# Edge counts written instead of added, counted by DVE in the first layer, and 25 dense buckets instead of 23

### What does this kernel compute?

```python
# x: (6250, 256); src, dst: (100000,), sorted by dst; all float32 or int32
x = x + graph_layer(layernorm(x))                 # weighted sum of 100000 gathered rows, then two products
x = x + mixture_of_experts(layernorm(x))          # 8 experts, top 2, 256 -> 1024 -> 256
h = layernorm(x)
for i in range(3):                                # the three passes
    g = h @ W[i]
    msg = g[row] * norm[:, None]                  # row, col: the edges and one self loop for each node
    g = segment_sum(msg, col, num_segments=6250) + b[i]
    h = relu(layernorm(g) * gamma[i] + beta[i])
x = x + h
x = x + slice_attention(layernorm(x))
```

### What does the change do?

The first two passes take 25 dense buckets instead of 23, so 392 tiles of edges go into A instead of 360, and those passes gather 390 tiles instead of 422. END stays at 754, and the third pass stays as it was. The scatter has no addition, and no scatter waits for another. What it writes is the count: DVE compares the key (dst, src) of each edge with the 64 after it and the 64 before it, four shifts at a time, in 16 steps of four operations within the first layer. An edge with an equal one ahead of it is sent to a cell of its own outside the buckets in use. SyncE loads each part of the lists with 64 more entries at either side.

```diff
@@ -75,7 +75,7 @@
 EP = -(-ET // GP)
 RG = 24
 MAXDEG = 64
-CHAINS = 4
+CHAINS = 2
 PC = 7
 PT = NT // PC
 AB = 4
@@ -83,7 +83,8 @@
 AHEAD_MM = 40
 EARLY = (10, 33)
 LATE = 42
-PLACED = 8
+PLACED = 1
+SEEN, SHIFTS = 64, 4
 SLACK = 12
 LANES, DOUBTS, ASIDE = 6, 21, 5
 SHIFT = 10
@@ -141,8 +142,8 @@
     return sum(1 for i in range(min(tiles, k // Q * Q + Q)) if i % ring // Q == x)
 
 
-WIDE, NARROW = Pass(23, 754, 3, 10, AHEAD_MM, 0), Pass(21, 734, 7, 14, AHEAD_MM, 0)
-PASSES = {1: Pass(23, 754, 3, 10, 0, 9), 2: WIDE, 3: NARROW}
+WIDE, NARROW = Pass(25, 754, 3, 10, AHEAD_MM, 0), Pass(21, 734, 7, 14, AHEAD_MM, 0)
+PASSES = {1: Pass(25, 754, 3, 10, 0, 9), 2: WIDE, 3: NARROW}
 F, TD, FN, TM = WIDE.F, WIDE.TD, NARROW.F, NARROW.TD
 ED = TD * P
 GM = ET - TM
@@ -1035,7 +1036,8 @@
             t8=sb("t8_r", [P, TG, 8], F32, ctx), i8=sb("i8_r", [P, TG, 8], U32, ctx),
             dsd=sb("dsd_r", [P, NT], F32, ctx), zero=sb("zero_r", [P, PC, P], BF16, ctx), bank=[pb(f"bank_r{k}", ctx) for k in range(8)],
         )
-        d.update(src=sb("src_d", [P, TD], I32, ctx), dst=sb("dst_d", [P, TD], I32, ctx), ints=sb("ints_d", [P, 4, TD], I32, ctx),
+        d.update(src=sb("src_d", [P, TD + 2 * SEEN], I32, ctx), dst=sb("dst_d", [P, TD + 2 * SEEN], I32, ctx),
+                 key=sb("key_d", [P, TD + 2 * SEEN], F32, ctx), equal=sb("equal_d", [P, SHIFTS * (TD + SEEN)], BF16, ctx), s_eq=sem("d_eq"), aside=sb("aside_d", [P, TD], F32, ctx), ints=sb("ints_d", [P, 4, TD], I32, ctx),
                  parts=sb("parts_d", [P, 3, TD], F32, ctx), flag=sb("flag_d", [P, 2], F32, ctx))
         b.update(both=sb("both_r", [P, KD, 2 * D], F32, ctx), bias=sb("bias_r", [P, D], F32, ctx),
                  xa=b["u1"][:, TAIL:2 * TAIL, :], gt=sb("gt_r", [P, TAIL, 2 * D], F32, ctx))
@@ -1140,7 +1142,12 @@
 def route_sync(sp, ins, dram, moe, b, d, q):
 
     for name in ("src", "dst"):
-        sp.dma_start(d[name][:, :], ins[name][0:ED].rearrange("(p n) -> p n", p=P)).then_inc(d["s_ed"], 16)
+        a = ins[name]
+        sp.dma_start(d[name][:, SEEN:SEEN + TD], a[0:ED].rearrange("(p n) -> p n", p=P)).then_inc(d["s_ed"], 16)
+        sp.dma_start(d[name][1:P, 0:SEEN], a[TD - SEEN:ED - SEEN].rearrange("(p n) -> p n", n=TD)[:, 0:SEEN]).then_inc(d["s_ed"], 16)
+        sp.dma_start(d[name][0:P - 1, SEEN + TD:], a[TD:ED].rearrange("(p n) -> p n", n=TD)[:, 0:SEEN]).then_inc(d["s_ed"], 16)
+        sp.dma_start(d[name][0:1, 0:SEEN], a[E - SEEN:E].rearrange("(p n) -> p n", p=1)).then_inc(d["s_ed"], 16)
+        sp.dma_start(d[name][P - 1:P, SEEN + TD:], a[0:SEEN].rearrange("(p n) -> p n", p=1)).then_inc(d["s_ed"], 16)
     sp.dma_start(b["wr"][:, :, :], ins["L0_ffn_Wr"].rearrange("(k p) e -> p k e", p=P)).then_inc(q["w"], 16)
     sp.dma_start(b["br"][:, :], ins["L0_ffn_br"].rearrange("(o e) -> o e", o=1).to_broadcast([P, NE])).then_inc(q["w"], 16)
     for e in range(NE):
@@ -1198,6 +1205,7 @@
 
         @block.gpsimd
         def _(g):
+            numbers(nc, d)
             run_pool(nc, c, r, g)
 
         @block.tensor
@@ -1415,7 +1423,13 @@
                 elif u == 30:
                     kept(i)
                 if i == LAG and u == 12:
-                    dense_places(v, c, d)
+                    edge_cells(v, c, d)
+                if i == LAG + 1 and u == 12:
+                    edge_keys(v, d)
+                if LAG + 2 <= i < LAG + 2 + SEEN // SHIFTS and 12 <= u < 16:
+                    edge_counts(v, d, i - LAG - 2, u - 12)
+                if i == LAG + 2 + SEEN // SHIFTS and u == 12:
+                    dense_places(v, d, COUNTED)
 
             v.memset(r["rows"][:, :, D:AW], 1.0).then_inc(q["ones"], 1)
             v.memset(b["zero"][:, :, :], 0.0).then_inc(q["zero"], 1)
...
@@ -1771,13 +1792,11 @@
 
     k, x = n // CHAINS, n % CHAINS
     col = x * (TD // CHAINS) + k
-    if k == 0:
+    if n == 0:
         g.wait_ge(d["s_ix"], PLACED)
-    else:
-        g.wait_ge(d["s_acc"][x], 16 * k)
     nc.gpsimd.indirect_dma_start(
         out=dram["A"][:, :], out_offset=bass.IndirectOffsetOnAxis(ap=d["place"][:, col:col + 1], axis=0),
-        in_=d["one"][:, col:col + 1], in_offset=None, compute_op=ALU.add).then_inc(d["s_acc"][x], 16)
+        in_=d["one"][:, col:col + 1], in_offset=None).then_inc(d["s_acc"][x], 16)
 
 
 def block_of(b):
@@ -1942,34 +1961,105 @@
                 g.wait_ge(s_st[b % 2], 16 * halves_before(b, 2))
 
 
-def dense_places(v, c, d):
-
-
-    ints, parts, flag, s_ed, s_ix = d["ints"], d["parts"], d["flag"], d["s_ed"], d["s_ix"]
-    v.memset(d["one"][:, :], 1.0)
-    v.tensor_copy(flag[:, 0:1], c["apart"][:, :]).then_inc(s_ix, 1)
-    v.wait_ge(s_ix, 1)
-    v.tensor_scalar(flag[:, 1:2], flag[:, 0:1], float(F * P), None, ALU.mult).then_inc(s_ix, 1)
-    v.wait_ge(s_ix, 2)
-    v.wait_ge(s_ed, 32)
-    v.tensor_scalar(ints[:, 0, :], d["src"][:, :], 7, None, ALU.arith_shift_right)
-    v.tensor_scalar(ints[:, 1, :], d["src"][:, :], P - 1, None, ALU.bitwise_and)
-    v.tensor_scalar(ints[:, 2, :], d["dst"][:, :], flag[:, 1:2], float(F * P), ALU.max, ALU.min).then_inc(s_ix, 1)
-    v.wait_ge(s_ix, 3)
+def numbers(nc, d):
+    nc.gpsimd.iota(d["aside"][:, :], [[1, TD]], base=0, channel_multiplier=TD,
+                   allow_small_or_imprecise_dtypes=True).then_inc(d["s_ed"], 16)
+
+
+def edge_cells(v, c, d):
+
+
+    ints, parts, flag, s_eq = d["ints"], d["parts"], d["flag"], d["s_eq"]
+    src, dst = (d[name][:, SEEN:SEEN + TD] for name in ("src", "dst"))
+    v.tensor_copy(flag[:, 0:1], c["apart"][:, :]).then_inc(s_eq, 1)
+    v.wait_ge(s_eq, 1)
+    v.tensor_scalar(flag[:, 1:2], flag[:, 0:1], float(F * P), None, ALU.mult).then_inc(s_eq, 1)
+    v.wait_ge(s_eq, 2)
+    v.wait_ge(d["s_ed"], 176)
+    v.tensor_scalar(ints[:, 0, :], src, 7, None, ALU.arith_shift_right)
+    v.tensor_scalar(ints[:, 1, :], src, P - 1, None, ALU.bitwise_and)
+    v.tensor_scalar(ints[:, 2, :], dst, flag[:, 1:2], float(F * P), ALU.max, ALU.min).then_inc(s_eq, 1)
+    v.wait_ge(s_eq, 3)
     v.tensor_copy(parts[:, 0:2, :], ints[:, 0:2, :])
-    v.tensor_scalar(d["place"][:, :], ints[:, 2, :], 7, BUCKET, ALU.arith_shift_right, ALU.logical_shift_left)
-    v.tensor_scalar(ints[:, 3, :], ints[:, 2, :], P - 1, None, ALU.bitwise_and).then_inc(s_ix, 1)
-    v.wait_ge(s_ix, 4)
-    v.tensor_copy(parts[:, 2, :], ints[:, 3, :])
+    v.tensor_scalar(ints[:, 3, :], ints[:, 2, :], 7, None, ALU.arith_shift_right).then_inc(s_eq, 1)
+    v.wait_ge(s_eq, 4)
+    v.tensor_scalar(ints[:, 0, :], ints[:, 2, :], P - 1, None, ALU.bitwise_and)
+    v.tensor_copy(d["place"][:, :].bitcast(F32), ints[:, 3, :])
     v.scalar_tensor_tensor(out=parts[:, 0, :], in0=parts[:, 1, :], scalar=float(NT), in1=parts[:, 0, :],
-                           op0=ALU.mult, op1=ALU.add).then_inc(s_ix, 1)
-    v.wait_ge(s_ix, 5)
+                           op0=ALU.mult, op1=ALU.add).then_inc(s_eq, 1)
+    v.wait_ge(s_eq, 5)
+    v.tensor_copy(parts[:, 2, :], ints[:, 0, :]).then_inc(s_eq, 1)
+    v.wait_ge(s_eq, 6)
     v.scalar_tensor_tensor(out=parts[:, 0, :], in0=parts[:, 0, :], scalar=float(P), in1=parts[:, 2, :],
-                           op0=ALU.mult, op1=ALU.add).then_inc(s_ix, 1)
-    v.wait_ge(s_ix, 6)
-    v.tensor_copy(ints[:, 0, :], parts[:, 0, :]).then_inc(s_ix, 1)
-    v.wait_ge(s_ix, 7)
-    v.tensor_tensor(d["place"][:, :], d["place"][:, :], ints[:, 0, :], ALU.bitwise_or).then_inc(s_ix, 1)
+                           op0=ALU.mult, op1=ALU.add).then_inc(s_eq, 1)
+    v.wait_ge(s_eq, 7)
+    v.tensor_scalar(parts[:, 2, :], ints[:, 2, :], float(F * P), None, ALU.is_ge).then_inc(s_eq, 1)
+
+
+def edge_keys(v, d):
+
+
+    key, s_eq, wide = d["key"], d["s_eq"], d["equal"][:, 0:2 * (TD + 2 * SEEN)].bitcast(F32)
+    v.tensor_scalar(key[:, :], d["dst"][:, :], float(F * P), float(-(F * P // 2)), ALU.min, ALU.add).then_inc(s_eq, 1)
+    v.tensor_copy(wide, d["src"][:, :]).then_inc(s_eq, 1)
+    v.wait_ge(s_eq, CELLED + 2)
+    v.scalar_tensor_tensor(out=key[:, :], in0=key[:, :], scalar=float(N), in1=wide, op0=ALU.mult, op1=ALU.add).then_inc(s_eq, 1)
+
+
+assert F * P // 2 * N + N < 1 << 24
+
+
+def edge_counts(v, d, k, u):
+
+
+    key, equal, s_eq, W = d["key"], d["equal"], d["s_eq"], TD + SEEN
+    n, a = CELLED + 3 + 5 * k, SHIFTS * k + 1
+    total, prior = d["parts"][:, 1, :], d["parts"][:, 2, :]
+    after, before = (d["ints"][:, x, :].bitcast(F32) for x in range(2))
+    if u == 0:
+        v.wait_ge(s_eq, n)
+        later = bass.AP(key, a, [[TD + 2 * SEEN, P], [1, SHIFTS], [1, W]])
+        v.tensor_tensor(equal[:, :].rearrange("p (k w) -> p k w", k=SHIFTS), later,
+                        key[:, 0:W].rearrange("p (o w) -> p o w", o=1).to_broadcast([P, SHIFTS, W]), ALU.is_equal).then_inc(s_eq, 1)
+    elif u == 1:
+        v.wait_ge(s_eq, n + 1)
+        v.tensor_reduce(after, equal[:, :].rearrange("p (k w) -> p w k", k=SHIFTS)[:, SEEN:SEEN + TD, :],
+                        AX.X, ALU.add).then_inc(s_eq, 1)
+    elif u == 2:
```

(43 more changed lines are left out.)

### What does the profiler show before the change?

How to read it: one execution, slowest core, us unless ns; L and a number is a source line. 1 busy time by engine, 2 the same in 40 slices (tenths; PEclk the granted TensorE clock), 3 DMA queues, 4 the chain that set the end, 5 groups by cost and what they waited for, 6 DMA issues and landing times. The chain is left out here.

```text
span 4114.8 us, 52771 instructions
## 1 busy us (share of the span) xinstructions
PE 3357.9 (82%) x17969; PEld 2386.0 (58%) x18159; DVE 1809.1 (44%) x5559; ACT 1022.4 (25%) x2263; POOL 2859.9 (70%) x2691
## 2 busy tenths in 40 slices
PE   1666667666589999989757999979999699999968
PEld 1455555554477878778644566645555455565547
DVE  5545454555641111111255333453333646766763
ACT  1333333333212222222251111221111312323320
POOL 5777777777558878777677777757777577766600
PEclk6888787888789999999888999989999899999979
DMA  6444445444246666666665666646666466555532
GB/s 190 156 140 156 156 138 159 155 144 139 48 138 183 186 178 189 178 187 182 180 196 160 194 190 194 188 121 189 192 190 187 126 181 188 176 169 172 164 135 106
DMA packets 413793, 678.98 MB, mean 165 GB/s; under 512 B 119576, under 2 KB 308543, under 8 KB 412751
## 3 DMA queue, kind: packets, MB, share of 16 engines
q0 software_dynamic: 161760, 300.42, 28.2%
q1 hardware_dynamic: 242206, 361.45, 26.8%
q10 hardware_dynamic: 9552, 13.63, 1.0%
HBM read 566.65 MB, written 108.61 MB: 164 GB/s over the span
## 5 line engine op out<-in xcount | busy, mean ns | idle before, releaser
L2648 POOL DMA_INDIRECT rows_h<-table,step_src x1298 | 1275.2, 982 | 497.9 <-issue 390.2
L2687 PE MATMUL bank_g<-X,piece_h 128*128 128x512 bf16 x3093 | 1032.9, 381 | 0.0
L907 POOL DMA_INDIRECT rows_r<-table,step_src x782 | 754.2, 964 | 247.6 <-issue 221.7
L2689 PE MATMUL bank_g<-third_h,piece_h 128*128 128x256 bf16 x3283 | 897.8, 273 | 10.5 <-issue 0.4
L932 PE MATMUL bank_r<-rows_r,hots_r 128*128 128x257 f32 x1564 | 519.6, 485 | 342.6 <-ACT rows_r L917 342.3
L1778 POOL DMA_INDIRECT kept_A<-one_d,place_d x360 | 576.8, 1602 | 116.4 <-issue 106.8
L932 PEld LDWEIGHTS bank_r<-rows_r,hots_r 128*128 128x128 f32 x1564 | 353.0, 239 | 482.2 <-ACT rows_r L917 403.8
L2687 PEld LDWEIGHTS bank_g<-X,piece_h 128*128 128x128 bf16 x3283 | 322.5, 98 | 368.4 <-issue 16.5
L917 ACT ACTIVATE rows_r<-rows_r,step_w 128x256 f32<-128x256 f32 x782 | 341.9, 498 | 608.6 <-DMA rows_r<-table,step_src 608.6
L943 DVE TENSOR_SCALAR hots_r<-lane,step_dst 128x128 f32<-128x128 f32 x782 | 231.0, 304 | 478.5 <-PE bank_r L932 465.6
L1905 PE MATMUL pY_e<-w_e,h_e 128*128 128x256 f32 x1680 | 382.1, 386 | 0.0
(11 more groups left out here) (373 smaller groups left out, 3870.2 us busy)
## 6 DMA issues: line engine op xcount, KB each, us to landing
w_e<-in_L_ffn_W SPq DMA_DIRECT2D x114, 1024.0 KB, 7.9
piece_h<-kept_A SPq DMA_DIRECT2D x469, 224.0 KB
kept_A<-zero_r SPq DMA_DIRECT2D x161, 224.0 KB, 3.8
rows_h<-table,step_src POOLq DMA_INDIRECT x1298
got_c<-y SPq DMA_DIRECT2D x14, 896.0 KB, 10.3
kept_sw<-vec_g SPq DMA_DIRECT2D x49, 256.0 KB
rows_r<-table,step_src POOLq DMA_INDIRECT x782
table<-ACC SPq DMA_DIRECT2D x48, 256.0 KB
```

The source lines that it names most:

```text
L907: nc.gpsimd.indirect_dma_start(out=r["rows"][:, x, 0:D], out_offset=None, in_=r["table"][:, :], in_offset=bass.IndirectOffsetOnAxis(ap=c[" ...
L2648: nc.gpsimd.indirect_dma_start(out=d["rows"][:, x, :], out_offset=None, in_=tables[l - 1][:, :], in_offset=bass.IndirectOffsetOnAxis(ap=c[ ...
L2687: pe.matmul(pD[o % 2][:, :], d["piece"][:, n % AB, x % PC, :], d["both"][:, t, :], start=(x == 0), stop=False)
L2689: mm = pe.matmul(pD[o % 2][:, 0:D], d["piece"][:, n % AB, x % PC, :], d["third"][:, t, :], start=False, stop=(x == NT - 1))
```

### How long did it take before?

| what | value |
|---|---|
| profiled execution, its own time | 4116.49 us |
| span of the profile | 4114.8 us |
| busy, PE / DVE / ACT / POOL | 82% / 44% / 25% / 70% |
| POOL, scatter of edges (L1778), 360 times | 576.8 us busy |
| POOL, gathers of the three passes (L2648), 1298 times | 1275.2 us busy |
| PE, dense products (L2687 and L2689), busy | 1032.9 and 897.8 us |
| mean DMA traffic | 165 GB/s |

### What was expected?

POOL's scattering of edges was taken to bind from the expert stage to the first pass, and TensorE the first two passes; -62 - 13 + 2 + 34 = -39 us gave 4086 us, range 4040 to 4130.

### Did it help?

Run time went down by 1.1%.

The changed kernel takes 4078.17 us (median of 4 runs, 4075.15 to 4080.69), against 4125.99 us for the kernel before on the same chip: a ratio of 0.9885, with an interval of 0.9868 to 0.9902. It is 48 us faster; 4086 us was forecast. The spans of the two profiles are 4114.8 and 4073.4 us, and the stages add up to the 41 us between them.

The account below looks back on a forecast made before the run.

Parts of the forecast that it names:

- The price of a scatter: Edge scatters on POOL: without the addition each costs what a plain result scatter costs, 0.99 us instead of 1.60.
- The rival: Edge scatters: two-byte elements, not the addition, cause the 1.60 us; expert stage 60 us longer, about 4215 us; slower: chance 0.11.
- The expert stage: Expert stage: POOL needs about 675 instead of 810 us, TensorE then binds; 55 us back plus 7 at its end.
- The combining stage: End of the combining stage, where POOL scatters alone: about 13 us of that tail go.
- The first layer: First layer: counting lands on DVE, whose six tiles of lead absorb it; 0 to 5 us, 2 in the sum.
- The passes: First two passes: TensorE binds, 98 more dense pairs cost 32 us, about 7 saved; about 17 us longer each.
- The sum: Whole kernel: -62 - 13 + 2 + 34 = -39 us, giving 4086 us, range 4040 to 4130.

### Why was the prediction right?

The main cause of the result is the addition taken out of the scatters. With that alone the kernel took 4015.85 us against 4121.55, 106 us less. The two other parts of the change cost time: with 23 buckets in place of 25 the changed kernel took 4029.17 us, a ratio to the kernel before of 0.9779 against 0.9885, about 44 us; and the counting lengthens the first layer by 20 us against the kernel before, and by 27 us against the changed kernel without the counting.

- **The price of a scatter.** The step was that a scatter without the addition costs what the scatter of results costs, 0.99 us instead of 1.60. It measured 0.99 us (387 us for 392), and 0.99 us as well where the addition alone was left out. The rival, that the 1.60 us come from the two-byte elements and not from the addition, is refuted by the same number. (The rival's own terms, 60 and 34 us more, give 4219 us, where the prediction names 4215.)
- **The expert stage.** 62 us were expected back, 75 came. The mechanism was right: POOL's work in the stage, with the short gaps between two DMAs, came to 804 us of 853 before and to 661 of 778 now, where 810 and 675 were forecast, and TensorE, which had waited 77.0 us for token rows, waits 22.9 us now. That is 54 us. (POOL did not issue quite without a break before, as the prediction has it: it waited 46 us for results of the experts, 27 of them at the start of the stage.) The term was too small because TensorE also became quicker: from the first token gather to the last result scatter it was busy for 773 us before and for 754 us now at the same count of matmuls, and the mean granted clock of the stage rose from 0.97 to 0.99 of 2.4 GHz. It goes the other way too: with 25 buckets and the addition kept TensorE waited 115.5 us there, and the same matmuls were busy for 790 us at 0.95. That the matmuls after a wait were the slow ones fits this, but no run isolates it. On the other side the 32 more scatters were taken as free there; the changed kernel with 23 buckets has a stage 8 us shorter.
- **The combining stage.** At its end POOL scattered alone, and 13 us of that tail were expected to go; the stage became 12 us shorter.
- **The first layer.** The prediction held that DVE, which works six tiles ahead of TensorE and waits for it much of the time, absorbs the counting, and gave it 2 us. (It read DVE's 267 us of idle time in a stretch as waits for TensorE; the row gives 261 of them to TensorE.) DVE does absorb it: with the comparisons replaced by reductions just as long, the layer took 9 us more than with no counting at all, and the gathers account for those 9 us. But the path here is POOL's: the gathers follow each other 0.30 us apart. The failed step is that only DVE was charged. A gather that starts while a wide comparison of two tensors runs is held until it is over, and 16 of them and the small additions after them made the gathers 20 us longer than in the kernel before (754.2 to 773.9 us) and 27 us longer than in the changed kernel without the counting (746.8 us), all of it on the path. With the comparison replaced by a reduction of the same length and output and one input, the gathers took 755.5 us and the layer was 18.6 us shorter.
- **The passes.** The step was that two more dense buckets cost TensorE about 25 us a pass, that TensorE is what binds, and that idle time takes up a part: 17 us each, 34 in all. TensorE's busy time rose by 24.5 and 22.5 us, and the passes grew by 22.0 and 8.7 us, 31 in all; in the changed kernel with 23 buckets they were 20.7 and 7.0 us shorter again. The first pass kept nearly all of it, the second absorbed 14 us in time that TensorE had stood idle there (46.5 us before, 32.5 after); why the first, idle for 51 us before and 48 after, absorbed so little is open. 64 gathers fewer saved POOL 64 us of busy time and brought nothing back; POOL now waits 60 us for TensorE in the first pass, where it waited 0.3 before.
- **The sum.** -62 - 13 + 2 + 34 was forecast, -75 - 12 + 20 + 31 came, with -3 and -2 us from the routing and the third pass. The profiled executions differ by 41 us where 39 were forecast, the medians by 48: a gain put 13 us too small in the expert stage and a cost put 18 us too small in the first layer nearly cancelled. That the total came out so close is luck; that the gain outweighs the cost is not.

Of the rules of the Trainium skill one bears on the first layer: the page SBUF — State Buffer, section "Who interferes with whom", says that a VectorE instruction with two SBUF inputs contends with a GpSimd instruction that reads SBUF, and that one with a single input outside the two-port modes does not. This trace agrees with that rule, if the gather is taken for an instruction that reads SBUF: 2.87 us for the gather beside the comparison of two tensors, 0.94 us beside the reduction. The same section infers that a `tensor_tensor` leaves descriptor generation alone; for these gathers, whose indices lie in SBUF, the measurement says otherwise and decides.

### What carries over to other kernels?

Price an operation by a twin that is already in the trace; here the scatter of results gave the price of the scatter of edges to 0.01 us. Where two engines bind a stage together, work moved off one is paid by the other: look at both before you trade gathers for matmuls. Test each part of a compound change alone, since here the plain write alone was over 50 us better than the whole (0.9749 of the time of the kernel before, against 0.9885), though without the counting its matrix holds a one where an edge occurs several times. When idle time of DVE is to be filled beside a POOL that issues gathers back to back, choose operations with one tensor input, or short ones.

### What did the runs show of the hardware?

- An indirect scatter of 128 two-byte elements took POOL 1.60 us with the addition and 0.99 us without, apart from 0.30 us to the next; in the pair that differs in the addition alone the destinations and the bytes were the same.
- A gather that started with a DVE comparison of two tensors (2.05 us) took 2.87 us; beside reductions of 2.04 and of 2.8 us gathers took 0.95 us in the mean. All 16 held gathers ended 0.81 or 0.82 us after the comparison, so each lost what was left of the comparison at its start, less 0.13 us: 1.9 us at the most. The 16 gathers held beside an addition of 392 elements lost 0.3 us on average.
- A gather under way when a comparison started was not held. Nor was one that started 0.01 us after it; there the comparison took 2.10 us, and the next gather was held:

```profile
877.18 2.10 DVE L2022 TENSOR_TENSOR equal_d<-key_d 128x1824 bf16<-128x1824 f32 x1
877.19 0.95 POOL L908 DMA_INDIRECT rows_r<-table,step_src  x1 [0.30 <-PE bank_r L933]
878.44 1.65 POOL L908 DMA_INDIRECT rows_r<-table,step_src  x1 [0.30 <-issue]
```
- When TensorE waited 77 us in 41 pieces of the expert stage, none over 10.9 us, its mean granted clock there was 0.97 of 2.4 GHz; with 23 us of waits it was 0.99, and the same matmuls were busy 19 us less; with 115.5 us of waits in 43 pieces it was 0.95, and they were busy 17 us more.
